# Moving the rank products, the high rows, the gate loads and the slot arithmetic of a fused attention and expert kernel

## The diff under test

It moves work and leaves the copies of the turned x (L710) on ScalarE, as before.

1. The loads of `wg_s` and of the two gates go from SyncE's queue to the head of ScalarE's; the load of W2's first part (`load_w12(1)`) goes behind those of x(1) and context(1).
2. For batches 0 to 9 the high halves are no longer made on VectorE from x, but on GpSimd by a copy of `xn2f` to f16 in `low_rows`; the wait for the scatter of three batches ago goes with it. VectorE keeps `shift`, in a function `centre_rows`.
3. `first_moments(m)` waits for GpSimd's `var_eps` (semaphore `s_ve`) instead of its `rstd`.
4. In expert steps 1 to 5 TensorE makes `rank(m)` (and in step 5 the counts) behind the turn of the gathered rows instead of ahead of u(i), and VectorE makes `slots(m)` behind `low(i)` instead of ahead of `combined(i)`. In step 5 `rest_of_rows` now comes ahead of `pads`.

```diff
             load_ctx(0)
-            sp.dma_start(wg_s[:], WgT.rearrange("(c p) e -> p c e", p=P)).then_inc(s_wg_in, 16)
             load_x(0)
...
             load_w12(0)
-            with nc.allow_non_contiguous_dma(reason="one gate to every partition"):
-                sp.dma_start(gates[:, 0:1], ...).then_inc(s_gate, 16)
-                sp.dma_start(gates[:, 1:2], ...).then_inc(s_gate, 16)
-            load_w12(1)
             load_x(1)
             load_ctx(1)
+            load_w12(1)
             load_w3(0)
...
                 pool.wait_ge(s_xf, m + 1)
+                if m >= ROWS:
+                    pool.wait_ge(s_scat[(m - ROWS) % 2], 16 * KT * TOP_K * ((m - ROWS) // 2 + 1))
+                pool.tensor_copy(xn2r[:, r, :, 0:D // 2].bitcast(F16), xn2f).then_inc(s_xh, 1)
+                pool.tensor_copy(xn2r[:, r, :, ID_AT].bitcast(I32), token[:, KT * m:KT * m + KT])
                 pool.wait_ge(s_xh, m + 1)
-                pool.tensor_copy(xn2r[:, r, :, ID_AT].bitcast(I32), token[:, KT * m:KT * m + KT])
                 pool.tensor_tensor(xn2r[:, r, :, D // 2:D].bitcast(F16), xn2f,
...
         def _(act):
+            act.dma_start(wg_s[:], WgT.rearrange("(c p) e -> p c e", p=P)).then_inc(s_wg_in, 16)
+            with nc.allow_non_contiguous_dma(reason="one gate to every partition"):
+                act.dma_start(gates[:, 0:1], ...).then_inc(s_gate, 16)
+                act.dma_start(gates[:, 1:2], ...).then_inc(s_gate, 16)
             act.wait_ge(s_qk, 1)
...
                 if on(i - 2) and pair(i - 2):
                     to_output(i - 2, (k4 - 2) % 4, 1, expert[u - 2])
-                if at in AT_PAIR and at > 0:
-                    rank(AT_PAIR[at])
-                    if AT_PAIR[at] == B - 1:
-                        count(B)
...
                 if at == 0:
                     pe.wait_ge(s_x2, B)
-                    rank(AT_PAIR[0])
+                if at in AT_PAIR:
+                    rank(AT_PAIR[at])
+                    if AT_PAIR[at] == B - 1:
+                        count(B)
...
-                at_least(dve, s_rstd, m - 1)
+                at_least(dve, s_ve, m - 1)
...
+            def centre_rows(m):
+                k = m % 2
+                dve.wait_ge(s_rstd, rstd_made(m))
+                dve.scalar_tensor_tensor(out=shift[:, k, :], in0=mv2[:, k, :, 0], scalar=-1.0, in1=rstd[:, half_of(m), 0:KT],
+                                         op0=ALU.mult, op1=ALU.mult).then_inc(s_shift, 1)
+
             def high_rows(m):
...
-                dve.wait_ge(s_rstd, rstd_made(m))
-                dve.scalar_tensor_tensor(out=shift[:, k, :], ...).then_inc(s_shift, 1)
...
                 if n in AT_STEP:
-                    high_rows(AT_STEP[n])
+                    centre_rows(AT_STEP[n])
...
                 if m is not None:
+                    centre_rows(m)
                     high_rows(m)
                     choose(m)
...
-                    if m is not None and at > 0:
+                    combined(i, expert[u])
+                    low(i, k)
+                    if m is not None:
                         if m == B - 1:
                             dve.wait_ge(s_cnt, 2)
                         slots(m)
+                        rest_of_rows(m)
                         if m == B - 1:
                             pads()
-                    combined(i, expert[u])
-                    low(i, k)
-                    if m is not None:
-                        if at == 0:
-                            slots(m)
-                        rest_of_rows(m)
-                        if m == B - 1:
                             other_slots()
```

More of the change, by code:

```diff
@@ L441, in _ @@
             load_w12(0)
-            with nc.allow_non_contiguous_dma(reason="one gate to every partition"):
-                sp.dma_start(gates[:, 0:1], g_xattn.rearrange("(a n) -> a n", a=1).to_broadcast([P, 1])).then_inc(s_gate, 16)
-                sp.dma_start(gates[:, 1:2], g_ffn.rearrange("(a n) -> a n", a=1).to_broadcast([P, 1])).then_inc(s_gate, 16)
-            load_w12(1)
             load_x(1)
             load_ctx(1)
+            load_w12(1)
             load_w3(0)
@@ L622, in _ @@
         def _(act):
+            act.dma_start(wg_s[:], WgT.rearrange("(c p) e -> p c e", p=P)).then_inc(s_wg_in, 16)
+            with nc.allow_non_contiguous_dma(reason="one gate to every partition"):
+                act.dma_start(gates[:, 0:1], g_xattn.rearrange("(a n) -> a n", a=1).to_broadcast([P, 1])).then_inc(s_gate, 16)
+                act.dma_start(gates[:, 1:2], g_ffn.rearrange("(a n) -> a n", a=1).to_broadcast([P, 1])).then_inc(s_gate, 16)
             act.wait_ge(s_qk, 1)
@@ L1083, in high_rows @@
                 h = half_of(m)
-                dve.wait_ge(s_rstd, rstd_made(m))
-                dve.scalar_tensor_tensor(out=shift[:, k, :], in0=mv2[:, k, :, 0], scalar=-1.0, in1=rstd[:, h, 0:KT],
-                                         op0=ALU.mult, op1=ALU.mult).then_inc(s_shift, 1)
                 if m >= ROWS:
```

## What the kernel has to compute

```python
x = x + tanh(g_xattn) * xattn(q=ctx, c=layernorm(x), wq, wk, wv)   # softmax over 256 context rows
xn = layernorm(x)
scores = xn @ Wg.T                      # 8 scores a row, top 2 kept
y_e = (silu(xn @ W1[e].T) * (xn @ W2[e].T)) @ W3[e].T
x = x + tanh(g_ffn) * sum over the two experts e of score_e * y_e
```

## Baseline

| | us |
|---|---|
| median of 3 runs | 602.07 |
| lowest, highest | 600.91, 604.39 |
| the profiled execution's own time | 603.64 |
| its span, first to last instruction | 601.9 |
| TensorE busy | 567.2 (94%) |
| VectorE busy | 323.2 (54%) |
| ScalarE busy | 322.2 (54%) |
| GpSimd busy | 251.0 (42%) |

### One profiled run, no edit

The page is one execution under the profiler, slowest core; times in us unless marked ns, Lnnn a source line. Parts: engine busy times, 40 slices in busy tenths (PEclk is TensorE's granted clock), DMA queues, the critical chain, the costliest instruction groups (busy, mean ns, idle before and its releaser), DMA issues.

```text
span 601.9 us, 14504 instructions
## 1 busy us (share of the span) xinstructions
PE 567.2 (94%) x4625; PEld 491.7 (82%) x4625; DVE 323.2 (54%) x922; ACT 322.2 (54%) x458; POOL 251.0 (42%) x232
## 2 busy tenths in 40 slices
PE   7999999999878999999999999999999999999995
PEld 6777877877766777888898898899889889888783
DVE  2489899988885666843334334334334333433332
ACT  3687989889853445344435435435445345344442
POOL 3037564747463656562332332432332432433323
PEclk9898999999897999999999999999999999999999
DMA  7546797867522333542222323223223223222322
GB/s 242 191 150 184 249 292 223 274 193 231 174 84 92 76 75 77 155 96 43 46 51 52 46 49 55 42 50 56 40 48 60 39 47 64 38 36 47 48 44 27
DMA packets 52371, 61.49 MB, mean 102 GB/s; under 512 B 7632, under 2 KB 46160, under 8 KB 52304
## 3 DMA queue, kind: packets, MB, share of 16 engines
q1 hardware_dynamic: 34656, 38.15, 20.9%
q0 software_dynamic: 13296, 18.23, 17.6%
q10 hardware_dynamic: 4352, 4.20, 2.0%
HBM read 36.90 MB, written 23.66 MB: 101 GB/s over the span
## 4 chain that ended last, share of the span: by engine, by line
PE 60%; DVE 18%; issue 6%; ACT 5%; DMA 4%; SPq 3%; POOL 3%; another core or an unknown queue 1%; POOLq 0%; DVEq 0%; ACTq 0%
PE psum L918 31%; PE psum L950 18%; PE psum L927 4%; PE psum L803 3%; PE psum L846 2%; DMA w_in<-in_W3T 2%; DVE w_lo L1053 2%; DVE w_lo L1046 1%; DVE xa L1137 1%; DVE arena L1352 1%; DVE stats L1145 1%; DMA xa<-in_x 1%; DVE xn2r L1090 1%; POOL rows_by_expert L571 1%
## 5 line engine op out<-in xcount | busy, mean ns | idle before, releaser
L603 POOL DMA_INDIRECT out<-w_in,id_s x71 | 128.4, 1809 | 247.7 <-ACT w_in L749 129.2
L918 PE MATMUL psum<-arena,w_hi 128*128 128x256 f16 x1408 | 213.8, 275 | 4.0 <-ACT arena L680 2.5
L918 PEld LDWEIGHTS psum<-arena,w_hi 128*128 x1408 | 138.1, 99 | 22.3 <-issue 5.2
L918 PE MATMUL psum<-arena,w_lo 128*128 128x256 f16 x704 | 135.5, 274 | 0.0
L680 ACT ACTIVATE arena<-psum 128x1024 f16<-128x1024 f16 (+1 forms) x39 | 36.9, 947 | 119.2 <-PE psum L846 114.6
L1352 DVE SCALAR_TENSOR_TENSOR arena<-psum,h_unit,arena 128x1280 f32<-128x1280 f32 x32 | 49.6, 1551 | 71.2 <-PE psum L918 64.4
L571 POOL DMA_INDIRECT rows_by_expert<-xn2r,slot_i x64 | 74.1, 1158 | 18.4 <-issue 16.8
L918 PEld LDWEIGHTS psum<-arena,w_lo 128*128 x704 | 69.3, 98 | 8.5
L803 PE MATMUL psum<-arena 128*128 128x264 f32 x256 | 66.9, 413 | 2.4 <-DVE place L1106 1.5
L725 ACT ACTIVATE arena<-psum,w_unscale 64x256 f32<-64x256 f32 x32 | 14.9, 467 | 88.1 <-PE psum L918 83.3
L803 PEld LDWEIGHTS psum<-arena 128*128 128x128 f32 x256 | 49.3, 200 | 13.5 <-DVE halves L1026 2.1
(11 more groups left out here) (191 smaller groups left out, 830.3 us busy)
## 6 DMA issues: line engine op xcount, KB each, us to landing
xa<-rows_by_expert SPq DMA_DIRECT2D x71, 136.0 KB
w_in<-in_W1T SPq DMA_DIRECT2D x8, 704.0 KB
w_in<-in_W2T SPq DMA_DIRECT2D x8, 640.0 KB, 4.9
w_in<-in_W3T SPq DMA_DIRECT2D x8, 640.0 KB
arena<-in_ctxT SPq DMA_DIRECT2D x16, 256.0 KB
xa<-in_x SPq DMA_DIRECT2D x16, 256.0 KB, 6.4
out<-xa ACTq DMA_DIRECT2D x16, 256.0 KB
out<-w_in,id_s POOLq DMA_INDIRECT x71, 4.5
```

The costliest lines, as they stand in the source:

```text
L603: pool.indirect_dma_start(out=out[:, :], out_offset=bass.IndirectOffsetOnAxis(ap=id_s[:, t8:t8 + 1], axis=0), in_=y_s[:, t8 % 4, :], in_of ...
L918: ins = pe.matmul(flat_ps[:, j * N2:(j + 1) * N2], w12[w_part][:, c, bass.ds(e * (2 * H) + j * P, P)], xg_t[:, k, x_part, c, :], start=(q ...
```

## A guess before measuring

Bounds: a loop through W3's load in attention, TensorE waiting for VectorE in expert steps 1 to 5, then TensorE. 603.64 - 7.0 - 0.2 - 1.3 + 0.5 - 1.0 = 594.6 profiled; median forecast 593.0, range 589 to 598.5.

## Measured

Faster: a run takes 1.3% less time than it did.

The changed kernel took 594.97 us (median; 590.59 to 598.21 in four runs) against 602.07: a ratio of 0.9871, 95% interval 0.9822 to 0.9919, so some 7.8 us less. It lies inside the forecast range, 2 us above its point. The profiled execution is the slowest of its four, 598.21 us with a span of 596.5. Against the profiled execution before, its expert stage (from the start of the maximum of step 15 to the end) is 11.6 us shorter and all that stands ahead of it 6.2 us longer; but that first stretch varies by as much between executions of other kernels (162.7 us in e12, 168.4 in e1), so the pair alone prices neither part.

The account below looks back on a forecast made before the run.

Parts of the forecast that it names:

- Part 1: Expert steps 1 to 5, rank behind u(i): TensorE's waits for VectorE go, 7.0 us faster (4 to 8.5).
- its upper end: Expert steps: 8.5 us gained if TensorE's short waits ahead of g(3) and g(4) go as well.
- Rival A: Expert steps: the wait only moves because VectorE needs 12.3 us for its loop; 597.6 us, chance 0.12.
- Part 2: Expert step 5, the plan: stall of 0.9 us ahead of g(7) covers the gather wait; net -0.2 us (-1.1 to +1.5).
- Part 3: Attention steps, high rows on GpSimd: 1.3 us gained in step 3, 0.5 us lost to collisions.
- rival C: Attention steps: GpSimd's copy is so slow that scatters and powers come late; kernel slower, 610 at 5 us a copy, chance 0.04.
- the gain of 1.3: Attention step 3: 0.73 us off VectorE plus 0.62 us wait for the power spared; 1.3 us taken (0.3 to 2.0).
- rival D: Attention steps: the high rows pay nearly in full, steps 5 to 15 shorter by 0.5 us each; 587 us, chance 0.07.
- 18 to 19: Attention steps, a sign of being right: W3 `squares` still 18 to 19 us apart from step 5 on.
- the collisions: Odd attention steps: the subtraction falls 0.8 us later, under `choose`; 0.4 spared, some 0.5 paid, +0.5 us in all (0 to 3).
- rival B: Attention steps, shared read port: GpSimd's copy holds up VectorE and ScalarE's chain, 6 us in all; 599 us, chance 0.09.
- Part 4: The start, moved loads: SyncE's queue loses three issues, x(2) lands earlier; 1.0 us faster (0 to 2.2).

Follow-up runs that it names:

- e12: The whole change, run again unaltered ten times beside other kernels on one chip: 596.90 us, ratio 0.9921 to the kernel before.
- e1: The kernel before with only the reordering of the expert steps (rank, slots, rest of rows): 594.12 us, ratio 0.9857.
- e2: The kernel before with only the high rows of batches 0 to 9 moved to GpSimd: 604.89 us, ratio 1.0062.
- e3: The kernel before with only the moved loads of the start: 600.38 us, ratio 0.9982.
- e5: The kernel before with only the wait of the first moments moved to `s_ve`: 601.29 us, ratio 0.9992.
- e13: The change with the high rows kept on VectorE (e4 unaltered), run beside the change: 592.88 us, ratio 0.9858.
- e10: The whole change plus 32 small unread products ahead of TensorE's weight sums in odd attention steps: 595.96 us, ratio 0.9906.
- e4: The whole change without GpSimd's copy, the high rows of batches 0 to 9 back on VectorE: 592.13 us, ratio 0.9850.
- e7: The whole change with GpSimd's copy made twice in a row: 598.77 us, ratio 0.9939.
- e6: The whole change with GpSimd's copy and subtraction held until VectorE has chosen the batch's experts: 598.94 us, ratio 0.9955.
- e9: e4 plus sixteen small unread products in TensorE's idle time ahead of the weight sums of odd steps: 591.8 us, ratio 0.9831.
- e11: e9 with SyncE holding the x and context loads in even steps until W3 has landed: 591.82 us, ratio 0.9831.

## Afterwards

### Why the prediction was right, and where it was not

**Part 1 (-7.0) held.** The rank products wait no more but for 0.87 us in step 1, a step is 11.4 us (11.54 forecast), and from 182 to 190 us, where g(1) and u(1) stand, the clock was full. The waits ahead of g(3) and g(4), which the forecast kept for its upper end, went as well. Parts 1 and 2 together were forecast at -7.2; the expert stage shows about -6.5, the medians of e1 -7.4 and its ratio -8.6 (interval -7.2 to -10.0). Rival A, a wait that only moves, is out: no idle time ahead of g(2) to g(6) or u with VectorE as releaser.

**Part 2 (-0.2) was half right.** The stall ahead of g(7) was 1.17 us (0.9 forecast) and the stretch to `mixed(6)` 9.55 (9.7). But the wait for the gather was said to be covered by it and was not: 1.18. The term should have been about +1.2 against the kernel before. That kernel's own 1.06 was not the rule either: the profiled executions of e2, e3 and e5, with the old order, show no such wait, and every one with the new order shows it, 0.29 to 1.30 us. Against them the term is nearer +2, past the forecast's end of +1.5. That the gather is held by GpSimd's own queue can be read after as before. Timeline of POOL, kernel after:

```profile
250.57 1.57 POOL L602 DMA_INDIRECT out<-w_in,id_s  x1 [3.35 <-DMA out<-w_in,id_s]
252.45 0.99 POOL L567 DMA_INDIRECT rows_by_expert<-xn2r,slot_i  x1 [0.30 <-issue]
```

The output rows wait 3.35 us for their predecessor's, and the last scatters stand behind them. Why the gather was not relatively earlier by the length of the stall was not tried, so this cause is read from the trace and not shown by a run.

**Part 3 (-1.3 + 0.5) had the wrong sign; this is the step that failed.** The copy took 0.61 us (0.8 forecast) and left GpSimd free time, so rival C is out. Yet the part cost 3.7 us alone and 4.0 inside the change, where -0.8 was forecast. Two terms are wrong. First, the gain of 1.3: it was taken from step 3, where VectorE waits for nothing but the power, and it was lost there to the same kind of collision. From the maximum of step 2 to that of step 3 it took 10.06 us in e3 (old parts), 9.88 in e2 (the copy alone), 9.81 in e13 (the wait on `s_ve` without the copy) and 9.80 in e10 (both), so about 0.2 of the 1.3. Timelines of POOL and DVE, e2 and then e13:

```profile
47.64 1.15 POOL L584 TENSOR_TENSOR xn2r<-arena,xn2r 128x512 f16<-128x512 f32 x1
47.74 1.10 DVE L1116 TENSOR_TENSOR placed<-hot,place 128x32 f32<-128x32 f32 x1
```
```profile
46.03 1.16 POOL L577 TENSOR_TENSOR xn2r<-arena,xn2r 128x512 f16<-128x512 f32 x1
46.04 1.62 DVE L1089 TENSOR_SCALAR xn2r<-xa,mv,rstd 128x256 f16<-128x256 f32 x2
```

In e2 the slots of batch 2 (L1116, 0.19 us in e3) stood under the subtraction, and gave back what the high rows had freed; in e13 the high rows themselves took 1.62 us instead of 0.72. Accordingly e5 shows nothing measurable for the wait on `s_ve`, and rival D's shorter steps did not appear: from step 5 on the W3 `squares` were 18.1 to 20.0 us apart in the kernel after, where the forecast had 18 to 19. Second, the collisions: I let the subtraction slide from L1125 under `choose`, at a net of 0.1 us a step. The copy was sized at 0.8 us; that would have put the subtraction 0.92 us behind the maximum's start, past the bias instruction at 0.73. It slid by 0.56, to 0.68, just ahead of it. In steps 5, 9 and 11 it covered L1131 whole, 1.12 us against 0.56, about 1.7 us over the three, and in step 6 the hot mask (1.18 us in the kernel after). The kernel without the copy (e4) pays instead 0.69 at L1124 in step 6 and 0.84 at its hot mask in step 8, so the even steps about cancel. That is rival B's mechanism, at less than its size of 6 us. The Trainium skill (SBUF — State Buffer, "Who interferes with whom") has the rule that a VectorE instruction with two SBUF inputs and a GpSimd instruction that reads SBUF exclude each other; the trace agrees, 1.12 us beside a subtraction of 1.16. The forecast also had the copy itself as a blocker, and e7 bears it out (0.55 us at L1134).

The rest, some 2 us, is not settled. Over the six odd steps 3 to 13 the loop has three parts: from the maximum to `lo3`, from there to the W3 `squares`, and on to the next maximum. Only the first tells the kernels apart: 44.57 to 45.67 us with the single copy (after, e2, e10, e12) and 42.68 to 43.67 without it (before and seven others), some 2 us, of which the collisions make 1.7. The other two overlap: e2 has 46.36 and 28.33 and e4 43.87 and 25.17, but e12 has 42.15 and 25.69. Taking the collisions away (e6) did not help. The mean granted clock was 0.987 in e12's runs and 0.990 in e13's; within e12 0.001 goes with about 0.55 us, so by estimate the clock could stand for some 1.8 us of the 4.0, but the products of e10 did not bring them back. Whether the rest comes from GpSimd's later power and scatters or from the lower clock behind longer waits, these runs don't separate.

**Part 4 (-1.0) was right in its mechanism and about its size**: x(2) came 1.6 us earlier (1.9 alone), and alone it gave -1.1, which isn't told apart from nothing. What was missing in the forecast is that step 1 can lose it at the lower clock. That is not the new order's doing: e1 and e5, with the old loads, stood the same 2.16 us at that place; e5 kept the full clock and e1 fell to 0.69 and 0.50 from 24 to 32 us. With the clock kept, the maximum of step 1 came at 27.5 to 27.7 with the new loads (e4, e9, e10), 2 us earlier than the 29.5 and 29.6 of e5 and the kernel before.

The total came out in its range because Part 1, the large term, held and because the range was wide. The miss of 4.5 us in Part 3 was partly hidden by luck: e1 gave 1.4 us more than the forecast, which its interval does not tell from nothing, and the first four runs of the change spread over 7.6 us and came out faster than the ten of e12. Those gave 4.8 us where the point of 593.0 says 9.1, and their interval leaves that point out, though 596.9 lies in the range. The best version leaves the high rows on VectorE: 592 to 593 us (e4, e13), ratio 0.985, better than both kernels (than the changed one by e12 and e13); e9 and e11 are as good within the intervals.

### What to carry to other kernels

Moving a small product behind a large one on the engine that sets the pace was worth about the waits it had (7.0 us forecast, 6 to 9 measured), and the length of the step behind it could be summed from the trace to about 0.1 us. Moving an elementwise operation off a busy engine gained nothing here where that engine itself waits at the next step; on GpSimd it also moves every operation behind it, and each place where these then overlap two-input VectorE instructions on the loop has to be priced in full, also in the step that seemed free. A few tenths in the length of the moved operation decide what is hit. Run a change of several parts part by part, and look at what one profiled execution shows in the profiles of other kernels before giving it a cause: here one part gained 6 to 9 us and another lost 4.

### What the runs showed of the hardware

A VectorE instruction of 0.16 us with two inputs in SBUF took 1.12 to 1.14 us when GpSimd's subtraction of 512 columns (1.16 us) began just before it (steps 5, 9 and 11 after), and ended with it. GpSimd's copy of 512 columns to f16 (0.61 us) does the same: beside it such an instruction took 0.55 us (e7). The high rows on VectorE, two instructions that take one tile and two per-row scalars, took 1.62 us instead of 0.72 when they began with the subtraction (e13).

In the kernel after an idle time of TensorE of 2.16 us was followed by a granted clock of 0.59 and 0.56 from 24 to 32 us, near the level of 1.2 GHz, and the sixteen products took 6.59 instead of 3.83 us. In e4 and e5 the same idle time of 2.16 us was followed by the full clock, so the length of the idle time alone did not decide it. Small products in the idle time did not decide it either: with sixteen of them and 1.75 us of idle time behind them the clock stayed full in e9 and was 0.81 and 0.77 from 24 to 32 us in e11. The spread between executions of one kernel (596.98 us at a mean granted clock of 0.996 to 605.80 at 0.978 in e3) broadly followed that clock.
